# Encoder: value bias ahead of the second division, key tiles turned and evicted ahead of the hidden ones, states' product first

### Which function is being tuned?

```python
for l in range(6):
    q, k, v = (heads(out @ W[l] + b[l]) for W, b in (Q, K, V))
    Qp, Kp = phi(q, omega[l]), phi(k, omega[l])      # exp(+-u - |x|^2 / 2), 16 features a head
    # chunks of 128 tokens: masked scores within a chunk, a running state for those before it
    num = tril(Qp @ Kp.T) @ v + Qp @ kv_before
    den = tril(Qp @ Kp.T).sum(-1) + Qp @ ksum_before
    a = (num / (den + 1e-6)) @ Wo[l] + bo[l]
    h1 = layer_norm(out + a, g1[l], be1[l])
    out = layer_norm(h1 + relu(h1 @ W1[l] + bf1[l]) @ W2[l] + bf2[l], g2[l], be2[l])
```

### What does the change do?

The order of instructions on three engines changes, and nothing else. VectorE does the second division (`normalise(i, 1)`) after the attention sum and the value bias instead of ahead of them. TensorE turns the keys before the hidden tile, and at the head of the next iteration does the states' product before the first feed-forward product. ScalarE evicts in that order, keys and then hidden tile, and both ahead of the fourth output tile.

```diff
@@ -586,10 +586,11 @@
             def iteration(i):
                 att, nxt, prev, ffn = valid(i), valid(i + 1), valid(i - 1), valid(i - 2)
 
+                if att:
+                    states(i)
                 if ffn:
                     up(i - 2, 0)
                 if att:
-                    states(i)
                     combine(i, 0)
                 if ffn:
                     up(i - 2, 1)
@@ -632,10 +633,10 @@
                     combine(i, 3)
                 if nxt:
                     scores(i + 1, 0)
+                if nxt:
+                    turn_keys(i + 1)
                 if prev:
                     turn_hidden(i - 1)
-                if nxt:
-                    turn_keys(i + 1)
 
             pe.wait_ge(masks_ready, 8)
             for i in range(-1, last + 2):
@@ -725,12 +726,12 @@
                     features(i + 1, kf, 1)
                 if prev:
                     normed(i - 1)
+                if nxt:
+                    turned_keys(i + 1)
+                if prev:
+                    turned_hidden(i - 1)
                 if att:
                     output(i, 3)
-                if prev:
-                    turned_hidden(i - 1)
-                if nxt:
-                    turned_keys(i + 1)
 
             act.wait_ge(w.cols_in, 16)
             act.wait_ge(consts_ready, 5)
@@ -845,11 +846,12 @@
                     query(i + 1)
                 if att:
                     mask(i, 2)
-                    normalise(i, 1)
                 if prev:
                     attention_sum(i - 1)
                 if nxt:
                     value(i + 1)
+                if att:
+                    normalise(i, 1)
                 if prev:
                     moments(i - 1, 0, h, h_ready, stats1, var1_ready)
                 if att:
```

### What did one profiled run look like?

One profiled execution on the slowest core, in us unless ns is written; L12 is line 12 of the kernel. 1 busy time (PEld: TensorE's weight loads), 2 busy tenths in 40 slices (PEclk: granted clock), 3 DMA queues, 4 the chain that ended last, 5 costly groups with the idle time before them and its releaser, 6 DMA issues. The chain is left out here.

```text
span 2631.3 us, 66592 instructions
## 1 busy us (share of the span) xinstructions
PE 2236.9 (85%) x28016; PEld 1480.5 (56%) x28016; DVE 1750.6 (67%) x4306; ACT 1087.0 (41%) x2036; POOL 982.8 (37%) x881
## 2 busy tenths in 40 slices
PE   1899999999999999999999779999657777688598
PEld 0566666666666666666666546666435555433365
DVE  2677777777777777777777445555477773278576
ACT  3344444344444444344443333333233432365465
POOL 2244545454544545445544511010132220276211
PEclk9999999999999999999999889999868875799799
DMA  4000000000000000100000000000000000200000
GB/s 150 1 2 2 1 2 2 1 2 2 1 2 2 1 2 2 49 2 2 1 2 2 1 1 1 1 1 1 0 2 4 4 4 4 90 0 1 5 13 17
DMA packets 13784, 25.12 MB, mean 10 GB/s; under 512 B 2224, under 2 KB 10800, under 8 KB 12720
## 3 DMA queue, kind: packets, MB, share of 16 engines
q1 hardware_dynamic: 13488, 20.87, 2.2%
HBM read 18.77 MB, written 2.10 MB: 8 GB/s over the span
## 5 line engine op out<-in xcount | busy, mean ns | idle before, releaser
L747 DVE TENSOR_TENSOR enc_sm<-enc_b_sc,enc_cm 128x2048 f32<-128x2048 f32 x192 | 440.0, 2292 | 201.2 <-PE enc_b_sc L453 200.9
L580 PEld LDWEIGHTS enc_b_a<-wts_mats,enc_hid 128*128 128x128 f32 x1536 | 195.9, 193 | 72.9 <-issue 57.5
L569 PE MATMUL enc_b_b<-enc_h1T,wts_mats 128*128 128x512 f32 x384 | 214.6, 641 | 23.2 <-ACT enc_h1T L700 21.6
L468 PE MATMUL enc_b_o<-enc_sm,enc_vx 128*32 128x128 f32 x6144 | 226.7, 277 | 7.5 <-DVE enc_sm L747 7.4
L657 ACT ACTIVATE enc_hid<-enc_b_b,wts_cols 128x512 f32<-128x512 f32 x192 | 131.9, 687 | 236.7 <-PE enc_b_b L569 236.7
L453 PE MATMUL enc_b_sc<-enc_qx,enc_kf 32*128 32x256 f32 x3072 | 220.0, 400 | 2.5 <-DVE enc_sm L747 1.3
L580 PE MATMUL enc_b_a<-wts_mats,enc_hid 128*128 128x128 f32 x1536 | 213.7, 283 | 0.0
L468 PEld LDWEIGHTS enc_b_o<-enc_sm,enc_vx 128*32 128x32 f32 x6144 | 159.3, 110 | 93.2 <-issue 87.4
L453 PEld LDWEIGHTS enc_b_sc<-enc_qx,enc_kf 32*128 32x128 f32 x3072 | 138.7, 184 | 94.3 <-issue 71.5
L1193 DVE TENSOR_TENSOR moe_hid<-moe_b_v,moe_act 128x512 f32<-128x512 f32 x128 | 88.4, 691 | 147.2 <-ACT moe_act L1113 147.2
L1113 ACT ACTIVATE moe_act<-moe_b_g 128x512 f32<-128x512 f32 x128 | 76.5, 597 | 219.3 <-PE moe_b_v L1068 219.2
(11 more groups left out here) (348 smaller groups left out, 5174.8 us busy)
## 6 DMA issues: line engine op xcount, KB each, us to landing
wts_mats<-in_enc_mats SPq DMA_DIRECT2D x6, 768.0 KB, 10.8
fir_tz<-in_dlt_long SPq DMA_DIRECT2D x4, 1024.0 KB, 9.2
wts_rows<-in_enc_rows SPq DMA_DIRECT2D x6, 448.0 KB, 10.9
top_resid<-in_x SPq DMA_DIRECT2D x8, 256.0 KB, 5.1
wts_mats<-in_moe_up SPq DMA_DIRECT2D x1, 2048.0 KB, 8.8
out_y<-moe_row SPq DMA_DIRECT2D x8, 256.0 KB, 2.3
wts_mats<-in_moe_down SPq DMA_DIRECT2D x1, 1024.0 KB, 10.8
late_up<-in_moe_up SPq DMA_DIRECT2D x1, 576.0 KB, 11.0
```

What stands on the lines that cost most here:

```text
L468: ins = pe.matmul(where[r], vx[:, b, t, 8 * f + 2 * r + par, :], sm[:, t % 2, r, 2 * f + par, :], start=(f == 0 and par == 0), stop=(par = ...
L569: pe.matmul(b_b[:, :], mats[:, layer(it), C_W1 + f * P:C_W1 + (f + 1) * P], h1T[:, :], start=True, stop=True).then_inc(hid_done, 1)
L580: ins = pe.matmul(b_a[:, t * D:(t + 1) * D], hid[:, f, t * P:(t + 1) * P], mats[:, layer(it), C_W2 + f * D:C_W2 + (f + 1) * D], start=(f = ...
L747: dve.tensor_tensor(sm[:, t % 2, :, :, :], b_sc[:, :, :].rearrange("p r (j i) -> p r j i", j=4), cm[:, :].unsqueeze(1).unsqueeze(1).to_bro ...
```

### How long did it take before?

| | |
|---|---|
| time, median of 3 | 2635.78 us (2635.03 to 2636.39) |
| the profiled execution's own time | 2633.05 us |
| its span | 2631.3 us |
| mean granted TensorE clock | 0.939 |

### What did the forecast say?

TensorE was taken to bound the encoder. Per iteration 1.1 + 0.35 - 0.1 = 1.3 to 1.35 us, times 47 iterations 61 to 64 us, from 2635.8 gave about 2574 us, range 2556 to 2602.

### What happened to the run time?

Change in run time: -2.7%.

The kernel takes 2564.82 us (median of 4 runs, 2560.39 to 2566.31) against 2635.41 us before in the same comparison: a ratio of 0.9731, with a 95% interval of 0.9714 to 0.9748. That is 70.6 us less, or 1.50 us for each of the 47 iterations in which the changed parts run.

A forecast was written before the change was run, and what follows sets the result against it.

The forecast's parts named there:

- What bounds the encoder: Encoder: TensorE bounds it, working except for waits of 13.0, 4.8 and 2.0 us over ten iterations.
- the part that was forecast as unchanged: Behind the encoder: what follows it was claimed to stay unchanged in time.
- The value bias: VectorE, ahead of the query exponents: with the second division behind it, it starts 1.1 us earlier, removing nearly all 1.3 us.
- The turned tiles: TensorE, keys and hidden tile: 0.6 us of waits go, about 0.25 us for key eviction comes, 0.35 us saved.
- The fourth mask: VectorE: it moves back 0.1 to 0.3 us, its reader comes forward to about 915.6; at most 0.1 us new wait.
- The sum: Whole kernel: 1.3 to 1.35 us an iteration, times 47 iterations, 61 to 64 us saved, giving about 2574 us.
- The clock: Encoder matmuls: busier TensorE granted 0.93 instead of 1.0, about 100 us more, near 2670 us; chance of slower 0.03.

### Why was the prediction right, and where its terms were off?

**The main cause.** The kernel became 70.6 us faster (2635.41 to 2564.82) because TensorE, which bounds the encoder, no longer waits 1.3 us in each iteration for VectorE's value bias. Over the whole profile the idle time ahead of the query exponents fell from 61.1 to 8.7 us. With VectorE's move alone the kernel saved 54.2 us (2636.76 to 2582.57). The second part, the order of turning, evicting and multiplying, saved 20.4 us alone (2616.33).

**What bounds the encoder.** The prediction took TensorE for the bound, so that every wait removed from it would shorten the iteration. That held: the waits removed over the whole profile are 52.4 us at the query exponents and, around the turned tiles, 38.4 us (23.2, 13.8 and 1.4) that became 21.5 (3.3, 5.3 and 12.9), so 16.9; together 69.3 of 72.6 us of span. Idle time elsewhere did not count: VectorE's, ahead of the feed-forward sum, grew from 1.4 to 2.3 us an iteration in the stretch from 800 to 1100 us while the iterations became shorter. Behind the last feed-forward product of the encoder the kernel took 1120.1 us before and 1118.9 after, so the part that was forecast as unchanged was.

**The value bias, 1.1 us an iteration forecast, 1.12 measured.** The step was that the value product is done 1.2 us before the bias starts, with the second division in between. The bias now starts 0.04 us behind the product, and with VectorE's move alone the time from one iteration to the next fell from 29.64 to 28.52 us (54.2 / 47 = 1.15 by the medians). That it is the bias and not the attention sum, which moved too and for which the query exponents also wait, was shown by moving the sum alone ahead of the division: 2633.41 against 2636.76 us, with the same idle 1.28 us ahead of the exponents.

**The turned tiles, 0.35 us an iteration forecast, 0.43 measured.** The step was that with the keys turned and evicted first, the states' product, which reads them, covers the eviction of the hidden tile. The waits were sized rightly: 0.62 us for the hidden tile (0.6 forecast) gave way to 0.25 us for the keys' eviction (0.25 forecast). With this part alone the time from one iteration to the next fell from 29.64 to 29.21 us, a little more than the waits did; that fits the profile's modelled ends, by which matmul groups that follow without a wait overlap a little (in one place by 0.08 us), and idle time does not count this. By the medians it is 20.4 / 47 = 0.43 too, but the interval of that comparison (11 to 21 us) would allow 0.35. The mechanism needs the matching order of the products: with the first feed-forward product put back ahead of the states' product, the kernel took 2596.61 us, 31.8 more, with a wait of 0.92 us an iteration for the hidden tile. Whether the fourth output tile's later eviction has a share in the gain is not shown.

**The fourth mask, up to 0.1 us of new wait forecast, none measured.** The step was that VectorE's multiplication with the fourth mask moves back while its reader on TensorE comes forward. Counted from the start of the value product, the mask starts 4.71 us later before and 4.88 after, so it moved back by 0.17 us (0.1 to 0.3 forecast), and its reader came forward by 1.13 (1.1 forecast). The margin between the mask's end and the reader's start fell from 1.59 to 0.29 us, but the reader was not held up; the idle time of that group over the whole profile is 7.5 us before and after. The step failed in charging for a wait where its own numbers (mask at 915.2 to 915.4, reader at 915.6) left a margin. How thin the margin is was shown with four small instructions, 0.87 us, put ahead of the mask: the kernel took 2595.77 us, 31.0 more. The reader then starts 0.15 us behind the mask's end, so of the 0.29 us only about 0.14 is spare.

**The sum.** The forecast of 2574 us was 9 us too slow: it holds 61.8 us of gain, 1.31 an iteration, and 70.6 / 47 is 1.50. The largest part of the gap is the 0.1 us charged for the mask's wait; the turned tiles add 0.08 and the value bias 0.02, and the forecast time rounds its sum of 1.35 down to 1.31. These give 1.55 us, as the period says, or 72.9 us in 47 iterations, against 72.6 between the two profiled executions and 70.6 between the medians.

**The clock.** The way to a slower kernel was a lower granted clock under a busier TensorE. In the stretch from 800 to 1100 us TensorE was busy 278.5 us before and 294.0 after, and the granted clock was 1.00, the full 2.4 GHz, both times.

### What carries over to other kernels?

When one engine bounds a pipeline and sits idle at one place in each iteration, look at what its releaser did just before: an engine with its instructions in a fixed order delays an urgent one by whatever stands ahead of it, and a block whose reader is far away (here a division whose result is needed only an iteration later) may change places with it, as it did here without a new wait on TensorE. Before moving more work behind, write down the margin of every later instruction on that engine; the one that falls from 1.6 to 0.3 us is the next limit, however idle the engine looks on the page. And where two evictions feed two products, look at both orders together: here the new order of the evictions under the old order of the products cost 0.92 us of wait an iteration, where the old orders cost 0.62 and the new ones 0.25.

### What did the runs show of the hardware that was not expected?

The same VectorE instruction, the division's multiplication in SBUF (128x128, two SBUF inputs), takes 0.29 us in the median of its executions and up to 1.19 us in some. In the kernel before, one long case lies beside a GpSimd operation on SBUF:

```profile
901.21 1.28 POOL L393 TENSOR_TENSOR enc_h<-enc_h,wts_rows 128x512 f32<-128x512 f32 x1
901.46 1.17 DVE L770 TENSOR_TENSOR enc_oT<-enc_oT,enc_den 128x128 f32<-128x128 f32 x1
902.56 1.27 POOL L395 TENSOR_TENSOR top_x<-enc_h,wts_rows 128x512 f32<-128x512 f32 x1
```

The VectorE operation ends at 902.63, 0.14 us after the GpSimd one (902.49), so it looks as if it ran only when the other was done. The change moved such meetings: over the whole profile the multiplication's mean fell from 540 to 406 ns, while the shift, a small operation on two SBUF inputs (128x4), rose from 802 to 977 ns. In one iteration after, the shift starts at 901.70 and ends at 902.72, where GpSimd's operation ends at 902.70:

```profile
900.66 2.04 POOL L411 TENSOR_TENSOR enc_qx<-enc_qf,enc_pm 128x512 f32<-128x512 f32 x2
...
901.70 1.02 DVE L828 SCALAR_TENSOR_TENSOR enc_shift<-enc_mv,enc_rstd 128x4 f32<-128x4 f32 x1
```

The Trainium skill, SBUF — State Buffer, section "SBUF: two separate sides", states that a VectorE operation with two SBUF inputs and a GpSimd operation that reads SBUF take a shared pair of ports as an exclusive lock, for the whole instruction; both traces agree, with ends 0.14 and 0.02 us behind the GpSimd operation's. The times here do not seem to hang on it: no wait of TensorE names either operation, and the multiplication's mean was 340 ns in the kernel with the order of TensorE and ScalarE alone (2616.33 us) and 608 ns in the faster one with VectorE's move alone (2582.57 us). No run here moved a GpSimd operation to test it by itself.
